# Order of attention pieces in the first pass of a fused adaLN and ternary FFN kernel

## The diff under test

In units 2 to 7 TensorE does the attended values of the unit before and the scores one behind the other, after the fourth head and ahead of the value rows. The bank of each head alternates with the unit, and scores and value rows take their banks accordingly. The out product of unit u-2 (for u from 3) stands behind the second head of unit u. The ternary weights are turned in units 5 and 7 and behind the out product of unit 8, at the end of unit 9 (the tenth). The engines that copy follow this order.

```diff
-    TERN_UNITS = (3, 5, 6)
+    TERN_UNITS = (5, 7, HALF + 2)
+    V_LAST = range(2, HALF)
...
+        def head_bank(u, h):
+            return proj_bank[(h + u) % 2 if u in V_LAST else h % 2]
+        def packed(u):
+            return head_bank(u, 0)[:, 0:2 * HG * TB]
+        def v_bank(u, t):
+            return head_bank(u, 1 - t if u in V_LAST else t)
... TensorE, first pass
+                if u in TERN_UNITS:
+                    tern_turn(TERN_UNITS.index(u))
+                if u > 2:
+                    for t in range(2):
+                        out_proj(u - 2, t)
                 qk_unit(u, 2)
-                if u > 1:
+                qk_unit(u, HG - 1)
+                if u in V_LAST:
+                    if u in (4, 5):
+                        tern_total(u - 3)
                     attend(u - 1)
-                qk_unit(u, HG - 1)
+                    score(u)
+                    if u == 2:
+                        tern_total(0)
+                    elif u == 3:
+                        x_turn(3)
                 v_unit(u, 0)
                 v_unit(u, 1)
-                if u in (2, 4, 5):
-                    tern_total((2, 4, 5).index(u))
-                score(u)
+                if u not in V_LAST:
+                    score(u)
                 if u == 0:
                     x_turn(1)
-                elif u == 3:
-                    x_turn(3)
-                if u in TERN_UNITS:
-                    tern_turn(TERN_UNITS.index(u))
-                if u > 0:
+                elif u == 1:
                     for t in range(2):
-                        out_proj(u - 1, t)
+                        out_proj(0, t)
... TensorE, waits
+                elif h == 0 and u - 1 in V_LAST:
+                    pe.wait_ge(v_kept, 2 * u - 1)
...
+                if u in V_LAST and t == 1:
+                    pe.wait_ge(shifted, u + 1)
+                else:
+                    pe.wait_ge(qk_kept, 2 * HG * (u + 1) - (0 if u in V_LAST else 2 - 2 * t))
... TensorE, second pass, units 8 and 9
+                if q == 0:
+                    for t in range(2):
+                        out_proj(u - 2, t)
                 attend(u - 1)
...
                     if b >= 0:
                         ffn2(b, 1)
+                    else:
+                        tern_turn(2)
... VectorE
             def attention_tail(u):
...
+                at_turn(u - 1, 0)
+                if u in V_LAST:
+                    softmax_shift(u)
+                at_turn(u - 1, 1)
+                keep_v(u, 0)
+                at_low(u - 1, 0)
+                if u in V_LAST:
+                    keep_v(u, 1)
+                at_low(u - 1, 1)
+                if u not in V_LAST:
+                    keep_v(u, 1)
+                    softmax_shift(u)
... ScalarE, first pass
+                    if h == 2 and u in TERN_UNITS:
+                        for b in range(2):
+                            tern_keep(TERN_UNITS.index(u), b)
+                    if h == 2 and u > 2 and u % 2 == 1:
+                        acc_keep(u // 2 - 1)
                     keep_qk(u, h)
...
+                    at_high(u - 1, 0)
+                    if u in V_LAST:
+                        exponent(u)
+                    at_high(u - 1, 1)
... ScalarE, unit 10
+                if u == TERN_UNITS[2]:
+                    for b2 in range(2):
+                        tern_keep(2, b2)
                 for h in range(HG):
                     keep_qk(u, h)
```

More of the change, by code:

```diff
@@ L262, in adaln_bitffn @@
         out_bank, turn_bank = [ctx.enter_context(nc.psum_tensor(name, [P, 512], F32)) for name in ("out_bank", "turn_bank")]
-        packed = proj_bank[0][:, 0:2 * HG * TB]
+        def head_bank(u, h):
[4 more added lines that the diff above has]
+            return head_bank(u, 1 - t if u in V_LAST else t)
         def att_pairs(u):
@@ L540, in _ @@
             sp.dma_start(f2_stage, ffn2_d).then_inc(f2_in, 16)
-            sp.wait_ge(tern_turned, 2 * len(TERN_ORDER))
-            sp.dma_start(g3_row[:, :], row(g3)).then_inc(g3_in, 16)
             sp.wait_ge(v_kept, 2 * HALF)
@@ L548, in _ @@
             load_gate(gate1, 0, 0, gate1_in)
+            sp.wait_ge(tern_turned, 2 * len(TERN_ORDER))
+            sp.dma_start(g3_row[:, :], row(g3)).then_inc(g3_in, 16)
             def store(b):
@@ L609, in qk_unit @@
                             for k in range(KD)]
-                    mm = three_pass(proj_bank[h % 2][:, s * QT:(s + 1) * QT],
+                    mm = three_pass(head_bank(u, h)[:, s * QT:(s + 1) * QT],
                                     [(hi[:, cols[k]], lo[:, cols[k]], x1_hi[:, Q, k, :], x1_lo[:, Q, k, :])
@@ L638, in v_unit @@
                     pe.wait_ge(vw_hi, g + 1)
-                pe.wait_ge(qk_kept, 2 * HG * u + 2 * HG - 2 + 2 * t)
+                if u in V_LAST and t == 1:
+                    pe.wait_ge(shifted, u + 1)
+                else:
+                    pe.wait_ge(qk_kept, 2 * HG * (u + 1) - (0 if u in V_LAST else 2 - 2 * t))
                 tok = slice(t * P, (t + 1) * P)
                 cols = [slice(SLOT + k * GC, SLOT + (k + 1) * GC) for k in range(KD)]
-                three_pass(proj_bank[t][:, :],
+                three_pass(v_bank(u, t),
                            [(x1_hi[:, Q, k, tok], x1_lo[:, Q, k, tok], w_hi[g % 2][:, cols[k]], w_lo[g % 2][:, cols[k]])
@@ L647, in score @@
                 pe.wait_ge(qk_kept, 2 * HG * (u + 1))
-                pe.wait_ge(v_kept, 2 * u + 1)
+                if u not in V_LAST:
+                    pe.wait_ge(v_kept, 2 * u + 1)
                 for t in range(2):
@@ L653, in score @@
                             tok = slice(t * P + j * TB, t * P + (j + 1) * TB)
-                            mm = pe.matmul(packed[j * TB:(j + 1) * TB, cols], q_t[:, h, tok], k_t[:, h, tok],
+                            mm = pe.matmul(packed(u)[j * TB:(j + 1) * TB, cols], q_t[:, h, tok], k_t[:, h, tok],
                                            start=True, stop=True)
@@ L666, in attend @@
                     pe.wait_ge(ada_made, 4)
-                elif u in TERN_UNITS:
-                    pe.wait_ge(tern_kept, 2 * TERN_UNITS.index(u) + 2)
+                elif u + 1 in TERN_UNITS:
+                    pe.wait_ge(tern_kept, 2 * TERN_UNITS.index(u + 1) + 2)
                 elif u == NU - 1:
@@ L762, in tern_turn @@
                     pe.wait_ge(tern_kept, 2 * p)
-                pe.wait_ge(at_lo_made, 2 * TERN_UNITS[p])
+                pe.wait_ge(at_lo_made, 2 * (TERN_UNITS[p] - 1))
                 for b in range(2):
@@ L967, in _ @@
                     attend(0)
+                if u in TERN_UNITS:
[3 more added lines that the diff above has]
+                        out_proj(u - 2, t)
                 qk_unit(u, 2)
-                if u > 1:
+                qk_unit(u, HG - 1)
+                if u in V_LAST:
+                    if u in (4, 5):
+                        tern_total(u - 3)
                     attend(u - 1)
-                qk_unit(u, HG - 1)
+                    score(u)
[3 more added lines that the diff above has]
+                        x_turn(3)
                 v_unit(u, 0)
                 v_unit(u, 1)
-                if u in (2, 4, 5):
-                    tern_total((2, 4, 5).index(u))
-                score(u)
+                if u not in V_LAST:
+                    score(u)
                 if u == 0:
                     x_turn(1)
-                elif u == 3:
-                    x_turn(3)
-                if u in TERN_UNITS:
-                    tern_turn(TERN_UNITS.index(u))
-                if u > 0:
+                elif u == 1:
                     for t in range(2):
-                        out_proj(u - 1, t)
-                if u == 1:
+                        out_proj(0, t)
                     condition_rows()
@@ L1276, in tern_thresholds, with tern_below @@
                 return n
-            def tern_make(p, n):
+            def tern_below(p, n):
                 i, dst = TERN_ORDER[p], tern[p % 2]
@@ L1282, in tern_make @@
                     dve.wait_ge(tern_turned, 2 * (p - 1))
-                n = own.up(dve.tensor_scalar(dst, tern_stage[i], thr[:, i, 1:2], None, ALU.is_lt))
+                return own.up(dve.tensor_scalar(dst, tern_stage[i], thr[:, i, 1:2], None, ALU.is_lt))
+            def tern_make(p, n):
+                i, dst = TERN_ORDER[p], tern[p % 2]
                 after(n)
@@ L1304, in keep_v @@
                     dve.wait_ge(cols_made, 2)
-                dve.tensor_tensor(v_sb[:, t, :], proj_bank[t][:, :], bv_row[:, u % 2, :], ALU.add).then_inc(v_kept, 1)
+                dve.tensor_tensor(v_sb[:, t, :], v_bank(u, t), bv_row[:, u % 2, :], ALU.add).then_inc(v_kept, 1)
             def softmax_shift(u):
-                src = packed.rearrange("p (a c) -> p a c", a=2 * HG)
+                src = packed(u).rearrange("p (a c) -> p a c", a=2 * HG)
                 dve.wait_ge(scored, u + 1)
@@ L1603, in _ @@
                         late_conditions()
```

(38 more changed lines are left out.)

## The computation

```python
x1 = _ln(x) * (1.0 + scale1) + shift1
qkv = (x1 @ qkv_w + qkv_b).reshape(Bc, Tc, 3, H, DH)
attn = softmax(einsum('bthd,bshd->bhts', q, k) * scale)
attn_out = einsum('bhts,bshd->bthd', attn, v).reshape(Bc, Tc, INNER) @ out_w + out_b
x = x + gate1 * attn_out
h = gelu((_ln(x) * (1.0 + scale2) + shift2) @ ffn_w1 + ffn_b1)
x = x + gate2 * (h @ ffn_w2 + ffn_b2)
# then: swish = silu(bit(x, w1, g1)); h = swish * bit(x, w2, g2); bit(h, w3, g3)
# bit: RMS norm, 8-bit rows, ternary weight round(tanh(w / mean|w|)) * arctanh(mean|w|)
```

## The kernel as it stood

| | before |
|---|---|
| median of three runs | 314.95 us |
| the profiled execution | 314.79 us, span 313.0 us |
| TensorE busy | 305.9 us (98%) |
| VectorE busy | 223.7 us (71%) |
| ScalarE busy | 185.7 us (59%) |
| GpSimd busy | 128.0 us (41%) |
| granted TensorE clock | 1.00 |

### Its profile

The page is one execution under the profiler, slowest core; times in us unless marked ns, Lnnn a source line. Parts: engine busy times, 40 slices in busy tenths (PEclk is TensorE's granted clock), DMA queues, the critical chain, the costliest instruction groups (busy, mean ns, idle before and its releaser), DMA issues.

```text
span 313.0 us, 9827 instructions
## 1 busy us (share of the span) xinstructions
PE 305.9 (98%) x4171; PEld 271.4 (87%) x4171; DVE 223.7 (71%) x451; ACT 185.7 (59%) x358; POOL 128.0 (41%) x109
## 2 busy tenths in 40 slices
PE   8999999999999999999999999999999999999986
PEld 6888989899898989989898998789997789998664
DVE  3675889847795994634569057879277888996996
ACT  2765474645534664466344936587655677468793
POOL 2366406200930992766120621147330255323590
PEclk9999999999999999999999999999999999999999
DMA  7789944500044546210020010200010200200011
GB/s 234 268 227 274 290 148 181 168 4 2 2 116 89 162 114 235 69 36 2 3 70 2 2 35 3 63 7 2 20 50 2 69 4 2 69 0 2 0 36 68
DMA packets 21171, 24.49 MB, mean 78 GB/s; under 512 B 2020, under 2 KB 18696, under 8 KB 21128
## 3 DMA queue, kind: packets, MB, share of 16 engines
q1 hardware_dynamic: 20752, 23.57, 25.0%
q10 hardware_dynamic: 376, 0.30, 0.3%
HBM read 22.74 MB, written 1.11 MB: 76 GB/s over the span
## 4 chain that ended last, share of the span: by engine, by line
PE 93%; DVE 2%; ACT 2%; issue 1%; ACTq 0%; DVEq 0%
PE proj_banks L589 43%; PE out_bank L589 16%; PE wide_banks L589 5%; PE turn_bank L589 5%; PE proj_banks L654 4%; PE att_banks L685 4%; PE wide_banks L884 2%; PE att_banks L589 2%; PE wide_banks L685 2%; PE att_banks L931 2%; PE att_banks L918 1%; ACT work L1977 1%; PE wide_banks L768 1%; PE att_banks L884 1%; PE proj_banks L884 1%
## 5 line engine op out<-in xcount | busy, mean ns | idle before, releaser
L1834 ACT ACTIVATE q_t<-proj_banks,bias_cols 128x256 f32<-128x256 f32 x64 | 30.4, 475 | 48.6 <-PE proj_banks L589 47.8
L589 PE MATMUL proj_banks<-x_hi,w_hi 128*128 128x256 f32 x252 | 52.5, 290 | 0.0
L589 PE MATMUL proj_banks<-x_hi,w_lo 128*128 128x256 f32 x252 | 49.6, 278 | 0.0
L589 PE MATMUL proj_banks<-x_lo,w_hi 128*128 128x256 f32 x252 | 49.6, 278 | 0.0
L589 PEld LDWEIGHTS proj_banks<-x_hi,w_hi 128*128 128x128 f32 x252 | 38.6, 188 | 3.6 <-issue 1.6
L589 PEld LDWEIGHTS proj_banks<-x_hi,w_lo 128*128 128x128 f32 x252 | 38.3, 188 | 0.0
L589 PEld LDWEIGHTS proj_banks<-x_lo,w_hi 128*128 128x128 f32 x252 | 38.2, 188 | 0.0
L1305 DVE TENSOR_TENSOR v_sb<-proj_banks,bv_row 128x512 f32<-128x512 f32 x32 | 22.0, 687 | 17.1 <-PE proj_banks L589 15.9
L1834 ACT ACTIVATE k_t<-proj_banks,bias_cols 128x256 f32<-128x256 f32 x64 | 30.1, 470 | 0.0
L1839 ACT ACTIVATE scores<-scores 128x256 f32<-128x256 f32 x16 | 6.7, 418 | 32.2 <-DVE scores L1314 32.2
L1337 DVE STREAM_TRANSPOSE att_banks<-att_banks 128x512 f32<-128x512 f32 x16 | 11.6, 727 | 18.4 <-PE wide_banks L685 17.9
(11 more groups left out here) (329 smaller groups left out, 790.5 us busy)
## 6 DMA issues: line engine op xcount, KB each, us to landing
stage<-in_L_cond_qkv_w SPq DMA_DIRECT2D x16, 256.0 KB, 3.6
gate<-gate_rows_scratch SPq DMA_DIRECT2D x48, 64.0 KB, 2.5
stage<-in_L_cond_qkv_w SPq DMA_DIRECT2D x4, 512.0 KB, 5.1
stage<-in_L_cond_out_w SPq DMA_DIRECT2D x16, 128.0 KB, 4.3
work<-in_L_ffn_w SPq DMA_DIRECT2D x2, 1024.0 KB, 5.6
xin<-in_x SPq DMA_DIRECT2D x7, 256.0 KB, 2.9
bv_row<-in_L_cond_qkv_b SPq DMA_DIRECT2D x4, 256.0 KB, 6.4
work<-in_L_cond_ada_w SPq DMA_DIRECT2D x1, 1024.0 KB, 8.7
```

Of the source, the lines that this page charges most:

```text
L589: mm = pe.matmul(dst, l, r, start=start and i == 0, stop=stop and i == len(seq) - 1)
L1834: act.activation(dst[:, h, :], proj_bank[h % 2][:, s * QT:(s + 1) * QT], ACT.Identity, bias=bias_cols[:, c:c + 1]).then_inc(qk_kept, 1)
```

## Expected

TensorE was taken to set the time; 1.1 us gained from switches, 0.3 to 0.8 paid and part of the drain perhaps won gave about 0.8 us less than 314.95: 314.1 us predicted, range 312.7 to 315.6.

## Measured

Change in run time: -0.29%.

The changed kernel takes 313.81 us (median of 22 runs, 313.08 to 315.8); the kernel before took 314.75 us beside it (median of 22, 313.86 to 317.01). The ratio is 0.9971, with a 95% interval from 0.9957 to 0.9985. The gain is 0.9 us, small but clear of the noise. The profiled execution of the changed kernel has a span of 312.1 us against 313.0 us.

The account below looks back on a forecast made before the run.

Parts of the forecast that it names:

- the switches: TensorE between wide and small-tile products: one entry and one exit go, 0.19 us a unit, six units, 1.1 us gained.
- The drain: Between the two small blocks on TensorE: 0.19 us expected to stay; if it goes as well, 1.1 us more gained.
- The pace of the wide products: TensorE's wide products follow at their own pace, 0.235 us or less per pair of 256-column products.
- The wait for the fourth head's copies: Scores right behind the attended values wait for copies: 0.05 to 0.1 us a unit, 0.3 to 0.6 us lost.
- The hold of the third head behind the third ternary weight: Unit behind that weight's turn: two ternary copies precede the first head's copies and may hold the third head 0.4 us.
- VectorE's chain: Two turns, the shift's two passes and a copy end some 0.4 us ahead of the next unit's first head.
- The strongest way to slower: VectorE's chain overruns, the score bank comes free 0.5 us late in each of six units: 317.0 us.
- The sum: Whole kernel: 1.1 us gained, 0.3 to 0.8 paid, part of the drain perhaps won; about 0.8 us less.
- The two costs: The scores' wait for the fourth head's copies, 0.3 to 0.6 us, and the third head's hold, 0.4 us.

## Afterwards

### Why the prediction was right

- *Main cause.* The prediction was that only the switches between full-size products and products on 32-row or 32-column tiles can be won, one entry and one exit in each of six units, 0.19 us a unit and 1.1 us in all. It was right, and this is the main cause of the measured gain. The same 1764 products, from the first head of unit 2 to the first head of unit 10, take 109.54 us before and 108.42 us after: 1.12 us less, with TensorE busy all the time in both. Added up from the starts, entries into the small blocks cost 0.55 us less (1.43 to 0.88 us) and first steps behind the attended values 0.68 us less (0.90 to 0.22 us), together 1.22 us; 0.10 us came back in other steps. An added pair of full-size products between the attended values and the scores made the kernel 1.15 us slower than the same pair ahead of both (316.56 against 315.41 us, uncertain by about 0.85 us). In the traces the same stretch grew by 1.21 us between these two, 1.19 us of it in entries and exits, 0.20 us a unit.
- *The drain.* The gap behind the last of the attended values was expected to stay. It stayed: 0.20 us in front of a head before, 0.20 us in front of the scores after, and 0.20 us in front of an added full-size pair. The Trainium skill, TensorEngine Tiling (Array Packing), Key Properties, says that changing the tiling mode, not just the tile, drains the engine. The trace agrees: attended values (32x32) and scores (128x32) are different modes, and between them stands the same 0.20 us as between attended values and full-size products. Two small blocks of different modes side by side save one entry and one exit, not a drain.
- *The pace of the wide products.* They run at 0.227 us per pair of 256-column products in some stretches and 0.235 us in others, at a granted clock of 1.00, which could have hidden or faked a gain of this size. Added up over the stretch of the 1764 products, what the steps away from the small blocks take above 0.1133 us per 256 columns comes to 1.90 us before and 1.93 us after. It is no part of the gain. What sets the pace stays open.
- *The wait for the fourth head's copies*, 0.3 to 0.6 us in the sum, did not come. This step missed. The copy ends at 110.02, the scores start at 110.07, and the attended values ahead of them take 1.00 us to the scores' first start, just what they take in front of a head. In all six units the gap in front of the scores is 0.20 us. The wait for the copies runs beside the drain; the prediction had counted it on top. But there is nothing to spare: the last copy ends 0.05 us ahead of the scores in four of the six units, and 0.05 us is also the distance where the scores did wait for that copy, in unit 2 of the kernel with the out product put back.
- *The hold of the third head behind the third ternary weight*, 0.4 us, did not come either. This step missed, and by a reading error: in unit 10 the attended values of unit 9 stand between the second and the third head. The ternary copies end at 145.15, the first head's copies at 145.93, and the third head starts at 147.34 right behind the attended values. Even without these the copies would have been in time, as the second head's last pair starts at 146.02.
- *VectorE's chain* was expected to end 0.4 us ahead of the next unit's first head. It ends 0.50 us ahead in unit 7 (113.14 against 113.64) and 0.48 to 0.50 us ahead in all six units. The strongest way to slower, an overrun of this chain, needed that margin to be gone.
- *The sum.* 0.8 us less was predicted and 0.94 us were measured. That they lie so close is in part luck. The two costs were taken at 0.3 to 0.8 us together, where their terms add up to 0.3 to 1.0 us, and neither came. With both at nought the sum would have been the 1.1 us of the switches, which is what the stretch shows. The profiled execution of the changed kernel gave back part of it outside the stretch: it was 0.6 us longer in a gap within the first attended values, ahead of the change's first unit, that comes and goes between executions.
- *What made it possible.* With the out product of the first pass put back behind the value rows of the same unit, the kernel took 318.91 us against 314.05 us before (by the ratio of the runs 0.6 to 1.8% slower). TensorE then waits in each of six units for the second low half of the attended values, and a tile's out product takes 2.12 us instead of 1.41 us. In the kernel before, no step of the out products in the stretch holds a wait that a later place could have saved. The deferral by one unit is not the gain, but the gain needs it.

### What to carry to other kernels

Where TensorE is busy all the time, look at the starts of its products rather than at idle time: in this kernel the entry into and the exit from a block of tiled products each cost about 0.1 us on top of a drain of 0.20 us behind the attended values, and blocks side by side pay them once. Measure such a cost by putting the same small piece of work between the blocks and ahead of them, and taking the difference; the difference has no part of the piece itself. Take it over a stretch of the traces with the same products, as waits and gaps elsewhere are as large as the effect. When blocks move together, count whose results now come late: here the consumer of the attended values had to go a unit later, or six waits of 0.7 us, 4.3 us in all, would have cost almost four times the 1.1 us gained.

### What the runs showed of the hardware

A long block of tiled products slows down in its middle. In the changed kernel the first 32 of the attended values' products start some 0.013 us apart by pairs, and the second half is slower. These lines are of unit 7:

```profile
109.28 0.27 PE L699 MATMUL att_banks<-v_sb,probs_t 32*32 32x128 f32 x2
109.30 0.27 PE L699 MATMUL wide_banks<-v_sb,probs_t 32*32 32x128 f32 x2
109.39 0.41 PE L699 MATMUL att_banks<-v_sb,probs_t 32*32 32x128 f32 x3
109.52 0.30 PE L699 MATMUL wide_banks<-v_sb,probs_t 32*32 32x128 f32 x2
109.56 0.31 PE L699 MATMUL att_banks<-v_sb,probs_t 32*32 32x128 f32 x2
109.59 0.31 PE L699 MATMUL wide_banks<-v_sb,probs_t 32*32 32x128 f32 x2
```

Behind the 32nd product there are two steps of 0.09 and 0.11 us, and then the pairs start 0.033 us apart. With an added pair of full-size products in the middle both halves go at the quick pace, 0.43 us each with the drain, and the whole is 0.14 us shorter, the pair itself not counted. So it is the place in the block that makes the second half slow, and not its operands. Why it does stays open.

A single gap in TensorE's queue comes and goes between executions of nearly the same code. In the attended values of unit 0 the 64 products took 1.09, 1.09, 1.09, 1.68, 1.76, 2.37 and 2.90 us in the seven profiled executions; the kernel before had 1.76 and the changed kernel 2.37, the kernel with the pair between 2.90 and the one with the pair ahead 1.09. The profile calls it issue. It is as large as what this change gains, so one span against one span could not have told the result; a stretch with the same work could.
